# Recommender tower on one core: another order of PE behind the lookups, and filler matmuls ahead of the last transposes

### What is the reference?

```python
e = jnp.stack([tbl_0[ids[:, 0]], ..., tbl_25[ids[:, 25]]], axis=1)          # 512 x 26 x 128
combined = jnp.concatenate([e, r_dense_x[:, None, :]], axis=1)              # 512 x 27 x 128
interact = jnp.einsum('bfd,bgd->bfg', combined, combined)
z = interact[:, _TRIU_I, _TRIU_J]                                          # 512 x 351
h = jnp.concatenate([z, r_dense_x], axis=1)
h = jnp.maximum(h @ W_top1 + b_top1, 0.0)                                  # 479 -> 512
h = jnp.maximum(h @ W_top2 + b_top2, 0.0)                                  # 512 -> 256
y = h @ W_top3                                                             # 256 -> 1
```

### What does the change do?

Before the first Gram stage one more group is transposed, and another of tile 1 moves ahead of the last lookup. In tiles 1 and 2 more groups are transposed, and two matmuls without use (`keep_busy`) are issued, ahead of the transposes of z. In tile 2 the last two groups are transposed between the parts of the first layer, and its second layer moves behind the last tile's first Gram half. In the last tile the dense product moves behind the second Gram half, followed by the bias of the second layer (`bias_last`) and three matmuls without use. VectorE transposes the last Gram products in three parts instead of two, and ScalarE packs its first two groups after the first part. ScalarE's order of copies follows.

```diff
 GROUPS = [[4, 4, 4, 3, 2], [4, 4, 4, 3], [4, 4, 4, 3], [4, 4, 4, 2, 1]]
 GROUP_AT = [(_t, _g, sum(GROUPS[_t][:_g]), _m) for _t in range(TILES) for _g, _m in enumerate(GROUPS[_t])]
 FIRST = [sum(len(_g) for _g in GROUPS[:_t]) for _t in range(TILES + 1)]
-GROUPS_AFTER = {2: [0], 3: [1], 4: [2], 5: [3], 6: [4], 7: [5], 8: [6]}
+GROUPS_AFTER = {2: [0], 3: [1], 4: [2], 5: [3], 6: [4], 7: [5], 8: [6, 7]}
 
 
 def first_tile(k):
...
 ZK = GAT[-1] // ZC
 assert ZK * ZC == GAT[-1] and ZK <= P and sum(GSIZE) == FI
 AHALF = 5
-JHALF = GFROM[AHALF]
+JPART = [0, GFROM[2], GFROM[AHALF], FI]
 
 
 def pair_rows():
...
                     pe.wait_ge(w2_in, 16 * C1 // 2)
                 elif t < TILES - 1:
                     pe.wait_ge(y_ready, t)
-                else:
-                    pe.wait_ge(group_used, FIRST[TILES])
-                    nc.tensor.matmul(ps_h2[t], ident[:, :], b2w3[:, 0, :], start=True, stop=False)
                 for c in range(C1):
                     pe.wait_ge(h1_relu, C1 * t + c + 1)
                     last = nc.tensor.matmul(ps_h2[t], h1T[:, t % 2, c, :], w2[:, c, :],
                                             start=c == 0 and t < TILES - 1, stop=c == C1 - 1)
                 last.then_inc(h2_done, 1)
+
+            def bias_last():
+
+                pe.wait_ge(group_used, FIRST[TILES])
+                nc.tensor.matmul(ps_h2[TILES - 1], ident[:, :], b2w3[:, 0, :], start=True, stop=False)
 
             pe.wait_ge(ident_r_ready, 1)
             keep_busy(WARM // 2)
...
                     transpose_group(n)
             gram(0, 0)
             lookup(FULL)
-            transpose_group(FIRST[2] - 2)
             gram(0, 1)
+            transpose_group(FIRST[2] - 1)
             lookup(FULL + 1)
-            transpose_group(FIRST[2] - 1)
             transpose_z(0)
             dense(0)
             pairs(0)
...
             layer2(0)
             gram(1, 1)
             dense(1)
-            transpose_group(FIRST[2])
-            transpose_group(FIRST[2] + 1)
+            for n in range(FIRST[2], FIRST[3] - 1):
+                transpose_group(n)
+            keep_busy(2)
             transpose_z(1)
-            transpose_group(FIRST[2] + 2)
+            transpose_group(FIRST[3] - 1)
             pairs(1)
-            transpose_group(FIRST[2] + 3)
             gram(2, 0)
             layer2(1)
             gram(2, 1)
             dense(2)
             transpose_group(FIRST[3])
+            transpose_group(FIRST[3] + 1)
+            keep_busy(2)
             transpose_z(2)
-            transpose_group(FIRST[3] + 1)
-            pairs(2)
             transpose_group(FIRST[3] + 2)
-            layer2(2)
+            pe.wait_ge(zT_done, TILES - 1)
+            for c in range(ZC):
+                layer1_pairs(2, 0, c)
+            transpose_group(FIRST[3] + 3)
+            for c in range(ZC - 1):
+                layer1_pairs(2, 1, c)
+            transpose_group(FIRST[3] + 4)
+            layer1_pairs(2, 1, ZC - 1)
             t = TILES - 1
-            transpose_group(FIRST[3] + 3)
-            transpose_group(FIRST[3] + 4)
             gram(t, 0)
+            layer2(t - 1)
+            gram(t, 1)
             dense(t)
-            gram(t, 1)
+            bias_last()
+            pe.wait_ge(zT_done, t)
+            keep_busy(3)
             for c in range(ZC):
                 transpose_last_z(c)
                 if c == 1:
...
             split_hi(FULL + 1)
             write_onehot(FULL + 1)
             copy_table(FULL)
-            copy_group(FIRST[2] - 2)
+            copy_group(FIRST[2] - 1)
             copy_table(FULL + 1)
-            copy_group(FIRST[2] - 1)
             relu1(0, 0)
             relu1(0, 1)
-            for n in range(FIRST[2], FIRST[2] + 3):
+            for n in range(FIRST[2], FIRST[3]):
                 copy_group(n)
             relu1(1, 0)
             relu1(1, 1)
-            copy_group(FIRST[2] + 3)
-            copy_group(FIRST[3])
-            copy_group(FIRST[3] + 1)
+            for n in range(FIRST[3], FIRST[3] + 3):
+                copy_group(n)
             relu1(2, 0)
+            copy_group(FIRST[3] + 3)
+            copy_group(FIRST[3] + 4)
             relu1(2, 1)
-            for n in range(FIRST[3] + 2, FIRST[4]):
-                copy_group(n)
             t = TILES - 1
-            act.wait_ge(gramT_done, t + 1)
             act.wait_ge(ztp_done, t - 1)
             for g in range(AHALF):
+                act.wait_ge(gramT_done, t + (1 if g < 2 else 2))
                 nc.scalar.copy(packed(t, g), square(g)).then_inc(z_act, 1)
             act.wait_ge(ztp_last, 1)
             act.wait_ge(h1_done, 2 * (t - 1))
...
                                     ).then_inc(gramT_done, 1)
 
             def pack_pairs(t, groups=range(len(GSIZE))):
-                dve.wait_ge(gramT_done, min(t, TILES - 1) + (2 if t == TILES - 1 else 1))
+                dve.wait_ge(gramT_done, t + (3 if t == TILES - 1 else 1))
                 if t >= 2:
                     dve.wait_ge(ztp_done, t - 1)
                 for g in groups:
...
             pack_pairs(2)
             copy_zT(2)
             finish(2)
-            transpose_gram(TILES - 1, 0, JHALF)
-            transpose_gram(TILES - 1, JHALF, FI)
+            for low, high in zip(JPART, JPART[1:]):
+                transpose_gram(TILES - 1, low, high)
             pack_pairs(TILES - 1, range(AHALF, AHALF + 2))
             pack_pairs(TILES - 1, range(AHALF + 2, len(GSIZE)))
             copy_last_zT(1)
```

### What did one profiled run look like?

One profiled execution on the slowest core, in us unless ns is written; L12 is line 12 of the kernel. 1 busy time (PEld: TensorE's weight loads), 2 busy tenths in 40 slices (PEclk: granted clock), 3 DMA queues, 4 the chain that ended last, 5 costly groups with the idle time before them and its releaser, 6 DMA issues.

```text
span 107.0 us, 3380 instructions
## 1 busy us (share of the span) xinstructions
PE 95.0 (89%) x1452; PEld 77.7 (73%) x1452; DVE 62.0 (58%) x96; ACT 57.5 (54%) x109; POOL 61.7 (58%) x69
## 2 busy tenths in 40 slices
PE   3999998999999999998999999989699698945991
PEld 3968576867768676677989997879587596834990
DVE  1499999999999999999906200660015502015101
ACT  5099999999999989949330340053300425003040
POOL 3777777777777777877777777777777000000000
PEclk9999999999999999999999999999999999996699
DMA  2699999987787886999422222221222100000000
GB/s 52 213 248 228 225 218 259 252 158 218 181 267 195 218 245 104 249 326 365 135 55 49 54 51 55 71 55 52 54 51 55 31 0 0 6 6 0 0 0 1
DMA packets 6717, 13.37 MB, mean 125 GB/s; under 512 B 2032, under 2 KB 3312, under 8 KB 6703
## 3 DMA queue, kind: packets, MB, share of 16 engines
q1 hardware_dynamic: 4718, 9.10, 31.2%
q0 software_dynamic: 1984, 4.07, 16.4%
HBM read 13.16 MB, written 0.00 MB: 123 GB/s over the span
## 4 chain that ended last, share of the span: by engine, by line
PE 47%; DVE 27%; issue 12%; ACT 7%; DMA 3%; SPq 1%; DVEq 0%; ACTq 0%
DVE onehot L564 15%; PE ps_gram L321 12%; PE ps_h L357 12%; DVE table_lo L553 7%; PE ps_h L298 6%; PE ps_h L382 5%; DMA table_raw<-in_tbl 3%; PE ps_h L352 3%; PE ps_gram L298 2%; PE ps_tp L308 2%; ACT away L457 2%; ACT table_hi L448 2%; DVE gramT L581 2%; PE ps_tp L382 2%; PE ps_z L330 1%
## 5 line engine op out<-in xcount | busy, mean ns | idle before, releaser
L263 POOL DMA_INDIRECT rows<-in_tbl,ids_sb x62 | 60.9, 983 | 20.1 <-issue 18.6
L564 DVE TENSOR_TENSOR onehot<-ids_bc,ps_h 125x1536 fp32r<-125x1536 int16 (+1 forms) x20 | 33.3, 1664 | 0.0
L298 PE MATMUL ps_gram<-onehot,table_hi 125*128 125x512 f32 x72 | 29.5, 428 | 1.8 <-DVE onehot L564 1.2
L298 PE MATMUL ps_gram<-onehot,table_lo 125*128 125x512 f32 x72 | 27.5, 397 | 0.0
L298 PEld LDWEIGHTS ps_gram<-onehot,table_hi 125*128 125x128 f32 x72 | 14.1, 198 | 8.0 <-DVE onehot L564 5.2
L484 ACT COPY featT<-ps_tp 128x512 f32<-128x512 f32 (+3 forms) x18 | 9.9, 563 | 16.3 <-PE ps_tp L308 16.3
L298 PEld LDWEIGHTS ps_gram<-onehot,table_lo 125*128 125x128 f32 x72 | 13.5, 188 | 3.7 <-DVE table_lo L553 0.8
L321 PE MATMUL ps_gram<-featT 128*26 128x26 f32 x1024 | 13.2, 194 | 3.2 <-ACT featT L484 1.3
L321 PEld LDWEIGHTS ps_gram<-featT 128*26 128x26 f32 x1024 | 11.0, 107 | 6.4 <-issue 3.9
L553 DVE TENSOR_TENSOR table_lo<-table_raw,table_hi 125x512 fp32r<-125x512 f32 x22 | 15.0, 687 | 0.5 <-ACT table_hi L448 0.5
L448 ACT CAST table_hi<-table_raw 125x1024 fp32r<-125x1024 f32 x11 | 11.5, 1045 | 4.1 <-DMA table_raw<-in_tbl 3.2
(11 more groups left out here) (50 smaller groups left out, 66.7 us busy)
## 6 DMA issues: line engine op xcount, KB each, us to landing
table_raw<-in_tbl SPq DMA_DIRECT2D x11, 448.0 KB
w<-in_W SPq DMA_DIRECT2D x6, 256.0 KB
ids_bc<-in_ids_lookup SPq DMA_DIRECT2D x10, 128.0 KB, 5.1
rows<-in_tbl,ids_sb POOLq DMA_INDIRECT x62, 4.2
table_raw<-in_tbl SPq DMA_DIRECT2D x11, 52.0 KB
denseT<-in_denseT SPq DMA_DIRECT2D x1, 256.0 KB, 4.0
b2w<-in_b2w SPq DMA_DIRECT2D x1, 256.0 KB
ids_sb<-in_ids SPq DMA_DIRECT2D x1, 52.0 KB, 1.9
```

Of the source, the lines that this page charges most:

```text
L263: nc.gpsimd.indirect_dma_start(out=rows[:, t % ROWB, n, :], out_offset=None, in_=tables[f], in_offset=bass.IndirectOffsetOnAxis(ap=ids_sb[ ...
L298: last = nc.tensor.matmul(table_bank[k][:, at:B], (table_hi, table_lo)[part][:, k % 2, c, :], onehot[:, k % 2, c, at:B], start=n == 0, sto ...
L564: nc.vector.tensor_tensor(onehot[:, k % 2, c:end, at:B], ids_of(k, 0).rearrange("k (o b) -> k o b", o=1).broadcast_to(part), row.rearrange ...
```

### How long did it take before?

| what | before |
|---|---|
| median of three runs | 109.51 us (109.38 to 110.33) |
| the profiled execution's own time | 108.77 us |
| its span in the profile | 107.0 us |
| PE busy | 95.0 us (89%) |
| PE weight loads busy | 77.7 us (73%) |
| VectorE busy | 62.0 us (58%) |
| ScalarE busy | 57.5 us (54%) |
| GpSimd busy | 61.7 us (58%) |
| chain that ended last | PE 47%, VectorE 27%, issue 12%, ScalarE 7% |

### What happened to the run time?

The edit saved 4.3% of the run time.

Over ten runs each, the changed kernel takes 104.97 us (104.25 to 105.86) and the kernel before 109.64 us (108.81 to 112.28). The ratio is 0.957, with a 95% interval of 0.9525 to 0.9616: faster by 4.3%. The profiled execution takes 105.0 us at a span of 103.2 us, 3.8 us under the 107.0 us of before. The profile of before came from one of its faster executions (108.77 us), so the traces show 3.8 us of difference where the medians show 4.7 us.

What follows compares the result with a forecast made beforehand. The bound was the chain behind the lookups, alternating between PE and the relay from Gram products to z. 0.8 + 1.09 - 0.6 + 0.4 + 1.4, about 3.1 us, plus 0.5 us gave 3.6 us saved: 105.9 us, 104.7 to 107.4 us.

Steps and rivals of the forecast that it cites:

- The moved dense product and the filled idle time: Last tile: dense product behind the last Gram half saves 1.09 us; PE's 2.1 us replacing 1.49 us idle loses 0.6 us.
- The clock: Before the last transposes: PE filled should hold the granted clock, 0.67 after the idle before; an estimated 1.4 us saved.
- the bias: Last tile: moved ahead of the last transposes, the second layer's bias gives back an estimated 0.4 us at the end.
- What holds the clock: Last tile: PE filled by dense product, fillers and bias together should hold the clock; no split between them.
- The copies' waits: Gram stages of tile 2 and last tile: waits of 0.77 and 0.54 us go; about 0.8 us net of later z.
- The pause for issue: Within the last Gram half: the 0.97 us idle for issue may shift or shrink, some 0.5 us saved.
- a way to no gain: All three tiles: fillers delay z about 0.9 us each and the clock falls nevertheless; time stays at 109.3 us.

### Why was the prediction right, and where a step missed?

The forecast was 105.9 us within 104.7 to 107.4 us; 104.97 us was measured, 0.93 us lower, near the fast end. The main cause of the measured gain is that PE no longer stands without work around the last tile's Gram products: that tile's dense product and bias moved behind the last Gram half, where PE had idled 1.49 us, and tile 2's second layer moved between the two Gram halves, where a pause of 0.97 us shrank to 0.06 us. With that idle time filled the clock no longer fell, which is worth 1.4 us. These two moves alone, on the kernel before, gave a ratio of 0.9676, where the whole change has 0.957. The traces put the gain at 3.8 us, term by term:

- **The moved dense product and the filled idle time: right.** It was forecast that dense product, bias and fillers would take 2.1 us where PE had idled 1.49 us, and that PE would then end last there. They took 2.04 us (1.09, 0.43 and 0.52 us), and ScalarE had packed its part of z 0.57 us before PE came to transpose it. With VectorE's transposes in two parts (the two moves alone) ScalarE was done 1.39 us after VectorE began, with three parts 1.25 us: 0.14 us less, where 0.57 us were to spare. So the third part was off the path in the changed kernel.
- **The clock: right; the bias: mis-sized.** 1.4 us were forecast for the clock and 0.4 us for the bias off the end; together 1.63 us were measured, from 7.36 to 5.73 us behind the first of the last transposes. Six fillers alone in the old order held the clock at 1.00, and the stretch took 5.99 us: 1.37 us for the clock, which leaves 0.26 us for the bias. The Trainium skill, "TensorE: Matmul & The Clock Gate", Part 1 (the HAM clock gate), says that the clock runs at one of two levels, 1.2 or 2.4 GHz; the trace agrees, with 0.50 in the windows of the kernel before from 97.5 to 100.5 us, 1.00 on either side, and 1.00 after the change.
- **What holds the clock: left unsplit.** The forecast said that PE filled would hold it, and counted the fillers as part of the filling. They are not needed: with all seven taken out of the changed kernel the clock stayed at 1.00 in all four executions, and the stretch ahead of the last transposes took 6.09 instead of 6.55 us. The useful work that was moved holds the clock. From tile 1's first Gram half on the fillers cost 0.44 us in the traces; the median without them, 105.65 us, was not lower, as a pause of 1.24 us fell into an earlier Gram half there.
- **The copies' waits: right in direction, mis-sized.** 0.8 us were forecast net of later z. Tile 1 gained 0.18 us (its z came to be transposed 1.1 us later after its second Gram half's start, up to 0.9 us had been forecast, and 0.27 us of it is a new wait for ScalarE's copy; the wait of 0.77 us went), and tile 2 gained 1.00 us; together 1.18 us. Up to tile 1's first Gram half 0.47 us were lost, which the forecast lacked, but not to the new order around the last two lookups: with the old order put back, PE took 16.66 us from the ninth lookup's last matmul to that Gram half, against 16.53 us in the changed kernel. The loss goes with pauses for issue, 0.74 us of them in the changed kernel and 1.2 us with the old order; the changed kernel with tile 2's second layer put back ahead of the last Gram halves, which has the new order there and none of them, took 15.61 us, less than the 15.89 us of before. Why they come and go at that place is open.
- **The pause for issue: the step that missed.** The forecast allowed some 0.5 us because the idle of 0.97 us for issue within the last Gram half might shift or shrink, without a mechanism. It shrank to 0.06 us, 0.91 us won, and that hung on one line of the change. The likely mechanism, read from sizes and times, is that PE uses up its instructions in the small Gram matmuls: in six kernels it went on 2.4 to 2.8 us after a memory burst of 16.4 KB, and 1.92 us of long matmuls between the halves left 0.06 to 0.35 us of pause. With tile 2's second layer put back ahead of both halves, all else as changed, a pause of 2.29 us opened and the kernel took 107.51 us. The move of the dense product alone made the pause worse, 2.39 us, since it had stood between the halves: that move alone gave 1.32 us from the last tile's first Gram half on, almost nothing but the clock.

The forecast sum of 3.6 us met the traces' 3.8 us, with the pause under-sized by 0.4 us and the copies by 0.4 us, against the 0.47 us lost early and 0.17 us less from clock and bias. That the total came so close is in part luck, as these misses largely cancel. The rest of the distance to the median comes from the profile of before: 108.77 us, with a median of 109.64 us.

The forecast also named a way to no gain, at 109.3 us: the fillers delay z by about 0.9 us in each of three tiles, and the clock falls nevertheless. The terms it names (1.31 us of waits and 1.09 us of dense product won, 2.7 us lost) add up to 109.8 us rather than 109.3 us. Neither condition came about: z came 1.1 us later in tile 1, but in tile 2 it was transposed 4.22 us after the second Gram half's start, where it had been 4.21 us, and the last tile's fillers cost 0.46 us; the mean clock was 0.999 to 1.000 in every execution of the changed kernel.

What stays open: why the kernel before spreads so far. Of the 14 executions of it beside the experiments 13 had a mean clock of 0.969 or 0.984 and took 109.24 to 111.38 us; the one with 1.00 took 107.58 us. By an estimate from the means, with 0.50 as the lower level, a mean of 0.984 over a span of 107.0 us is 3.4 us at that level, as in the trace, and 0.969 over 108.6 us is 6.7 us; so the executions at 0.969 may lose about twice as much to the clock as the traced one. One trace cannot show where. VectorE's three parts were not tried alone.

### What carries over to other kernels?

Before adding work without use to keep TensorE's clock, look for useful work that can wait: here one dense product and a bias, moved into the idle time, held the clock as well as fillers did, and added no work. Look at what it stood between before, though: the dense product moved alone made the pause for issue 1.4 us longer. Where hundreds of tiny matmuls run in a row, read the idle rows with "issue" beside the lone bursts of memory traffic, and try long matmuls in between; here the order of independent work decided between a pause of 2.29 us and one of 0.06 us. Judge a piece of an order change by stretches between fixed instructions of the trace, when pauses elsewhere come and go and are as large as the effect.

### What did the runs show of the hardware that was not expected?

- PE went on 2.4 to 2.8 us after a burst of 16.4 KB that itself fell within one window of 0.1 us. With nothing between two Gram halves of 128 matmuls each, PE stood still for 2.29 and 2.39 us; with 1.92 us of long matmuls between them, for 0.06 to 0.35 us.
- Pauses of nearly the same length do not cost the same. In one profiled execution the granted clock stayed at 1.00 after 2.39 us without work; in that of another kernel it fell to 0.50 after 2.29 us, while that kernel's other three executions had a mean clock of 1.00.
